# Edge work in four parts, mixing's sums and differences on TensorE, mirrored weights on ScalarE

### Which function is being tuned?

```python
# x: (32, 64, 128, 128) f32; weights1: (64, 64, 20, 20)
def dht_2d(x):                       # Hartley-like transform, normalised per plane
    f, ff = fftn(x), fftn(x[..., ::-1, ::-1])
    result = f.real - ff.imag
    norm = sqrt(sum(result * result))
    return result / norm             # 0 where norm is 0
def compl_mul2d(x1, x2):             # n: index k -> -k mod 20, both axes
    t1 = einsum('bixy,ioxy->boxy', x1, x2 + x2n)
    t2 = einsum('bixy,ioxy->boxy', x1n, x2 - x2n)
    return 0.5 * (t1 + t2)
x = x + idht_2d(pad(compl_mul2d(dht_2d(gn(x))[:, :, :20, :20], weights1)))   # gn: group norm
x = x + sobel_magnitude(gn(x))       # sqrt(gx*gx + gy*gy + 1e-8)
```

### Which lines change?

VectorE's edge work of a tile (two products, a sum, an addition) is issued in four parts, one in each of chunks 2 to 5 of the next tile. In mixing, TensorE forms sums and differences in PSUM with two new constant matrices, in nine folds; the scale is spread by TensorE too, and VectorE multiplies by it as it copies the folds out, into a layout with the mode as the slowest index. ScalarE mirrors weight piece 0 at the end of the first stage and piece 4 first in mixing; GpSimd mirrors piece 3 alone and forms no sums. In the last stage, half of GpSimd's clearing moves into steps 1 to 4, and one first-axis product of step 0 comes after that step's stencils.

```diff
-        "ident", "pair", "basis", "ones"]
+        "ident", "pair", "basis", "ones", "fold_sum", "fold_difference"]
+    m["fold_sum"] = np.kron(np.ones((2, 2)), np.eye(C))
+    m["fold_difference"] = np.kron(np.array([[1, -1], [1, -1]]), np.eye(C))
# first stage, ScalarE, after the last tile
+            act.wait_ge(w_in[0], 16)
+            flip(wmix, scaled_copy, 0).then_inc(flipped, 1)
             copy_modes(TILES - 1)
# first stage, VectorE
-                    if k == 2 and not is_first(i):
-                        edges(i - 1, 1 - par)
+                    if 2 <= k < 6 and not is_first(i):
+                        edges(i - 1, 1 - par, k - 2)
# mixing
-        operands = x_all[:, 0:B * 202].rearrange("p (q t m) -> p q t m", q=2, t=TILES)
+        operands = x_all[:, 0:B * 202].rearrange("p (m q t) -> p m q t", q=2, t=TILES)
+        FOLDS = TILES // 2 + 1
+        def folds(q, n):
+            half = slice(C * q, C * (q + 1))
+            bank = mix_ps[2 * (n % 2) + q][:].rearrange("p m b -> p (m b)")
+            src = grid[half]
+            (c0, m0), (c1, m1), (c2, m2) = halves()
+            if n < TILES // 2:
+                t = slice(2 * n, 2 * n + 2)
+                dst = bank[:, 0:360].rearrange("p (t a b) -> p t a b", t=2, b=MODES)
+                return [(dst, src[:, t, 1:H, :], True), (dst[:, :, :, 1:], src[:, t, m1[0], m1[1]], False),
+                        (dst[:, :, :, 0:1], src[:, t, m0[0], m0[1]], False)]
...
# mixing, GpSimd
-            weights(4)
+            weights(3)
             pool.wait_ge(pool_flipped, 1)
-            pool.wait_ge(scaled, 1)
-            pool.wait_ge(act_scaled, 1)
-            part(P, 0, 0).then_inc(parted_pool, 1)
-            pool.wait_ge(parted_pool, 1)
-            weights(3)
-            pool.wait_ge(pool_flipped, 2)
# mixing, TensorE
+            for n in range(FOLDS):
+                if n == 2:
+                    pe.wait_ge(scale_ready, 1)
+                    for q in range(2):
+                        half = slice(C * q, C * (q + 1))
+                        mm = nc.tensor.matmul(scale_ps[q], mat("fold_sum")[half], scale[half], start=True, stop=True)
+                    mm.then_inc(spread, 1)
+                if n >= 2:
+                    pe.wait_ge(fold_out, 2 * (n - 1))
...
+                for even, odd in zip(folds(0, n), folds(1, n)):
+                    done = []
+                    for q, (dst, src, start) in enumerate((even, odd)):
+                        done.append(nc.tensor.matmul(
+                            dst, mat("fold_sum" if start else "fold_difference")[C * q:C * (q + 1)], src,
+                            start=start, stop=not start, skip_group_check=True))
+                for q in range(2):
+                    done[q].then_inc(fold_pe[q], 1)
+            pe.wait_ge(fold_out, 2 * FOLDS)
+            pe.wait_ge(flipped, PIECES - 1)
+            pe.wait_ge(pool_flipped, 1)
# mixing, ScalarE
-            weights(0)
+            weights(4)
             act.wait_ge(root_in, 1)
             nc.scalar.activation(root, arg, ACT.Sqrt, scale=4.0 * NPIX).then_inc(rooted, 1)
-            act.wait_ge(scale_ready, 1)
-            for t in range(DVE_SCALED, TILES):
-                scaling = nc.scalar.activation(modes[:, t, :], modes[:, t, :], ACT.Copy, scale=scale[:, t:t + 1])
-            scaling.then_inc(act_scaled, 1)
             for n in (1, 2, 5, 6):
                 weights(n)
# mixing, VectorE: the scaling of modes and part(V, 1, 0), part(V, 0, 1), part(V, 1, 1) are gone
+            def scaled_fold(q, dst, src, t):
+                shape = [128, t.stop - t.start, dst.shape[1]]
+                return V.tensor_tensor(dst[:, :, q, t].rearrange("p m t -> p t m"), src,
+                                       scales[:, q, t].unsqueeze(2).to_broadcast(shape), ALU.mult)
+            for n in range(FOLDS):
+                for q in range(2):
+                    dve.wait_ge(fold_pe[q], n + 1)
...
+                    last.then_inc(fold_out, 1)
# last stage, GpSimd
-            for par in range(2):
-                nc.gpsimd.memset(coef_t[:, par, :, NB:PITCH], 0.0).then_inc(cleared, 1)
+            nc.gpsimd.memset(coef_t[:, 0, :, NB:PITCH], 0.0).then_inc(cleared, 1)
+            def clear(n):
+                nc.gpsimd.memset(coef_t[:, 1, 32 * n:32 * (n + 1), NB:PITCH], 0.0).then_inc(cleared, 1)
             def step(i, r):
+                if 1 <= at(i, r) <= 4:
+                    clear(at(i, r) - 1)
# last stage, TensorE
-                if not beyond(i, r + 3):
+                if not beyond(i, r + 3) and not before(i, r, 1):
                     first_axis(i, r + 3)
...
+                if before(i, r, 1):
+                    first_axis(i, r + 3)
```

More of the change, by code:

```diff
@@ L46 @@
 PIECES = C // WCH
-DVE_SCALED = 9
 WIDE = 8
@@ L157, in build @@
         w_in = [sem(f"w_in{n}") for n in range(PIECES)]
+        flipped = sem("w_flipped")
         def mat(name):
@@ L169, in build @@
             wmix = sb(mixing, "wmix", [128, C, MM])
-            pass1(nc, ps, sem, mat, x_p, w_i, mats, first, xbuf, modes, rows, late, small, bufs, wmix, w_in,
+            pass1(nc, ps, sem, mat, x_p, w_i, mats, first, xbuf, modes, rows, late, small, bufs, wmix, w_in, flipped,
                   mats_d, first_d, second_d)
-            mix(nc, sb, ps, sem, mat, x_p, x_all, xpad, modes, rows, late, small, wmix, w_in, mean1, corner, mscale,
-                x_in)
+            mix(nc, sb, ps, sem, mat, x_p, x_all, xpad, modes, rows, late, small, wmix, w_in, flipped, mean1, corner,
+                mscale, x_in)
         pass2(nc, sb, ps, sem, mat, x_p, out_p, mats, xpad, modes, group_rows(rows), corner, mscale, x_in)
@@ L218, in pass1_buffers, with pass1 @@
     return bufs
-def pass1(nc, ps, sem, mat, x_p, w_i, mats, first, xbuf, modes, rows, late, small, bufs, wmix, w_in,
+def pass1(nc, ps, sem, mat, x_p, w_i, mats, first, xbuf, modes, rows, late, small, bufs, wmix, w_in, flipped,
           mats_d, first_d, second_d):
@@ L379, in edges @@
                 pe.wait_ge(edge_in, (i + 1) * CHUNKS)
-                pe.wait_ge(edge_muled, i + 2)
+                pe.wait_ge(edge_muled, 2 * i + 4)
                 for a, flip in enumerate(("flip_half", "flip2_neghalf")):
@@ L459, in tile @@
                 act.wait_ge(pe_second, i + 1)
-                act.wait_ge(edge_muled, i + 1)
+                act.wait_ge(edge_muled, 2 * i + 2)
                 if is_first(i):
@@ L484, in tile, with scaled_copy @@
                     copy_modes(i - 1)
+            def scaled_copy(dst, src, sign):
+                return nc.scalar.activation(dst, src, ACT.Copy, scale=sign)
             for i in range(TILES):
                 tile(i, i % 2)
+            act.wait_ge(w_in[0], 16)
+            flip(wmix, scaled_copy, 0).then_inc(flipped, 1)
             copy_modes(TILES - 1)
@@ L492, in _ @@
             dve.sem_inc(mirrored, 2)
-            dve.sem_inc(edge_muled, 2)
+            dve.sem_inc(edge_muled, 4)
             dve.sem_inc(summed, 2)
@@ L497, in _, with edges @@
             nc.vector.tensor_copy(flips[:, 1, :], mat("flip2_neg")).then_inc(flips_ready, 1)
[L499 to L512, removed]
+            def edges(i, par, part):
+                if part < 2:
+                    if part == 0:
+                        dve.wait_ge(pe_edge, i + 1)
+                    nc.vector.tensor_tensor(edge_prod[:, :, :, part], edge[:, par, :, :, part],
+                                            edge_ps[:, part], ALU.mult).then_inc(edge_muled, 1)
+                elif part == 2:
+                    dve.wait_ge(edge_muled, 2 * i + 6)
+                    nc.vector.tensor_reduce(edge_sum[:], edge_prod[:].rearrange("p n b a -> p n (b a)"),
+                                            axis=AX.X, op=ALU.add).then_inc(edge_summed, 1)
+                else:
+                    dve.wait_ge(edge_summed, i + 1)
+                    dve.wait_ge(chunk_done, (i + 1) * CHUNKS)
+                    row = rows[:, 0, bass.ds(i, 1), :]
+                    nc.vector.tensor_tensor(row, row, edge_sum[:].unsqueeze(1), ALU.add).then_inc(tile_done, 1)
             def sums(i, k):
@@ L538, in tile @@
                         sums(i - 1, CHUNKS - 1)
-                    if k == 2 and not is_first(i):
-                        edges(i - 1, 1 - par)
+                    if 2 <= k < 6 and not is_first(i):
+                        edges(i - 1, 1 - par, k - 2)
             over_tiles(dve, tile)
             sums(TILES - 1, CHUNKS - 1)
-            edges(TILES - 1, 1)
+            for part in range(4):
+                edges(TILES - 1, 1, part)
             dve.wait_ge(stats_pe, TILES)
@@ L567, in mirrors, with flip, mix @@
     return [(d, m, 1.0) for d, m in halves()] + [(d, m, -1.0) for d, m in back] + [((both, both), (both, both), 1.0)]
-def mix(nc, sb, ps, sem, mat, x_p, x_all, xpad, modes, rows, late, small, wmix, w_in, mean1, corner, mscale, x_in):
+def flip(wmix, scaled_copy, n):
+    o = slice(n * WCH, (n + 1) * WCH)
```

(83 more changed lines are left out.)

### What did one profiled run look like?

How to read it: one execution, slowest core, us unless ns; L and a number is a source line. 1 busy time by engine, 2 the same in 40 slices (tenths; PEclk the granted TensorE clock), 3 DMA queues, 4 the chain that set the end, 5 groups by cost and what they waited for, 6 DMA issues and landing times.

```text
span 2261.3 us, 54772 instructions
## 1 busy us (share of the span) xinstructions
PE 2147.4 (95%) x20404; PEld 1564.9 (69%) x20404; DVE 1799.2 (80%) x2702; ACT 1960.1 (87%) x3688; POOL 1631.3 (72%) x931
## 2 busy tenths in 40 slices
PE   5999999999992789999999999999999999999998
PEld 4888888888882656666666666666666666666665
DVE  4888888888887558877877877877887887887777
ACT  5988889888884369899899899899899989989998
POOL 4777777677667257777777777777777777777776
PEclk9999999999996779999999999999999999999999
DMA  7777777777774216666566666666666666656664
GB/s 214 216 204 211 205 207 207 206 207 208 201 188 84 75 57 189 176 196 193 176 195 188 181 192 187 186 182 192 186 186 187 191 182 193 193 176 190 199 190 137
DMA packets 808226, 414.62 MB, mean 183 GB/s; under 512 B 20784, under 2 KB 807216, under 8 KB 807344
## 3 DMA queue, kind: packets, MB, share of 16 engines
q1 hardware_dynamic: 807984, 411.30, 63.5%
HBM read 277.00 MB, written 134.22 MB: 182 GB/s over the span
## 4 chain that ended last, share of the span: by engine, by line
PE 64%; DVE 0%; issue 0%; ACT 0%; POOLq 0%; POOL 0%; DVEq 0%; ACTq 0%
PE g_ps L1107 45%; PE y_ps L1099 10%; PE v_ps L1087 7%; PE v_ps L1075 1%; PE g_ps L1127 0%; DVE xbuf L1259 0%; DVE coef L1275 0%; POOLq L930 0%; POOL p_lo L1048 0%; ACT coef_t L1215 0%; PE y_ps L1127 0%; DVE g_ps L1265 0%; ACT g_ps L1180 0%; ACT p_hi L1161 0%; ACT g_ps L1186 0%
## 5 line engine op out<-in xcount | busy, mean ns | idle before, releaser
L1107 PE MATMUL g_ps<-p_hi,stencil 128*128 128x512 f32 x2048 | 851.2, 416 | 2.5 <-POOL p_lo L1048 2.5
L1048 POOL TENSOR_TENSOR p_lo<-pairs,p_hi 128x1032 fp32r<-128x1032 f32 x256 | 617.0, 2410 | 313.8 <-ACT p_hi L1161 313.8
L1107 PE MATMUL g_ps<-p_lo,stencil 128*128 128x512 f32 x2048 | 818.0, 399 | 0.0
L1107 PEld LDWEIGHTS g_ps<-p_hi,stencil 128*128 128x128 f32 x2048 | 386.9, 189 | 278.1 <-POOL p_lo L1048 143.4
L1265 DVE TENSOR_TENSOR g_ps<-gx,g_ps 128x512 f32<-128x512 f32 x512 | 350.5, 696 | 255.9 <-ACT g_ps L1180 255.2
L1043 POOL TENSOR_TENSOR pairs<-xbuf 128x1032 f32<-128x1032 f32 x256 | 488.1, 1907 | 33.5 <-DVE xbuf L1259 13.7
L1287 DVE SCALAR_TENSOR_TENSOR xbuf<-xbuf,rows,g_ps 128x256 f32<-128x256 f32 x1024 | 439.6, 478 | 38.2 <-ACT g_ps L1186 29.5
L1107 PEld LDWEIGHTS g_ps<-p_lo,stencil 128*128 128x128 f32 x2048 | 387.4, 189 | 81.9
L330 POOL TENSOR_TENSOR m_lo<-xbuf,m_hi 128x512 fp32r<-128x512 f32 x256 | 305.2, 1195 | 178.9 <-ACT m_hi L444 178.9
L1186 ACT ACTIVATE g_ps<-g_ps,rows 128x256 f32<-128x256 f32 x1024 | 408.1, 448 | 24.6 <-DVE g_ps L1265 6.0
L527 DVE TENSOR_REDUCE rows<-square 128x1024 f32 (+1 forms) x256 | 310.8, 1214 | 90.7 <-ACT square L476 88.6
(11 more groups left out here) (124 smaller groups left out, 2316.4 us busy)
## 6 DMA issues: line engine op xcount, KB each, us to landing
xbuf<-x SPq DMA_DIRECT2D x256, 512.0 KB, 5.2
xbuf<-x SPq DMA_DIRECT2D x512, 256.0 KB, 3.2
out<-xbuf SPq DMA_DIRECT2D x512, 256.0 KB, 2.9
wmix<-weights SPq DMA_DIRECT2D x8, 800.0 KB, 11.9
second_sb<-second SPq DMA_DIRECT2D x1, 1230.0 KB, 8.3
mats_sb<-mats SPq DMA_DIRECT2D x1, 704.0 KB, 6.5
first_sb<-first SPq DMA_DIRECT2D x1, 32.0 KB, 5.6
```

What stands on the lines that cost most here:

```text
L1048: nc.gpsimd.tensor_tensor(p_lo[:, r % 2, :, 0:W + 1], pairs[:, r % 2, :, 0:W + 1], p_hi[:, r % 2, :, 0:W + 1].bitcast(FP32), ALU.subtract) ...
L1107: mm = nc.tensor.matmul(g_ps[h][:, axis], stencil[:, m, :], p[:, r % 2, 4 * h:4 * h + 4, o:o + W], start=n == 0, stop=n == len(todo) - 1)
```

### What were the times without the change?

| what | before |
|---|---|
| median of three runs | 2263.78 us (2262.36 to 2263.88) |
| the profiled execution's own time | 2263.11 us |
| its span | 2261.3 us |
| PE, DVE, ACT, POOL busy | 95%, 80%, 87%, 72% |
| first stage ends, about | 682 us |
| mixing's products | 723.4 to 768.6 us |
| first transposes of the last stage | 799.6 us |
| granted clock 284.5 to 326 us, 710 to 740, 780 to 800 | 1.00, 0.72, 0.59 |
| PE busy, of 41.5 us from 284.5 us | 40.56 us |
| DVE's edge block at 281.8 us: products, sum, addition | 0.75, 0.69, 1.32 us |

### Did it help?

The kernel now needs 1.6% less time.

| what | before | after |
|---|---|---|
| median of four runs | 2263.31 us (2262.36 to 2263.88) | 2226.84 us (2225.13 to 2227.21) |
| ratio, 95% interval | | 0.9838 [0.9821, 0.9855] |
| span of the profiled execution | 2261.3 us | 2225.0 us |
| TensorE's first matmul to mixing's first VectorE copy | 659.7 us | 645.1 us |
| from there to the first product of mixing | 40.9 us | 24.9 us |

The kernel is 36.5 us faster, where 23 us was forecast; the time lies 1.2 us under the range. The lower five landmarks differ by 14.6, 16.0, 0.8, 0.6 and 4.4 us, which is, to the rounding, the 36.3 us between the spans and 0.2 us that the start took longer.

A forecast was written before the change was run, and what follows sets the result against it. Three stages in a row, each with its own limit, TensorE 98% busy in the first. First stage 8, mixing 12, last stage 3.5, less 0.5 for constants: 23 us gained, hence 2241 us, range 2228 to 2253.

The forecast's parts named there:

- matmul idle is only 9.2 us, so I book 8 us: First stage: spreading VectorE's edge block hides most of it; matmul idle in the 560 us stretch is 9.2 us, gain 8 us.
- four short parts that hide in some 0.6 us of slack each: First stage: the 2.8 us edge block, spread over four chunks with some 0.6 us VectorE slack each, mostly hides.
- Mixing: 12 us forecast: Mixing: TensorE forms the sums while VectorE drains them, so products start near 711 us instead of 723 us.
- the 8 to 20 us given: Mixing: the seven folds remaining once the scale is known at about 691 us take 8 to 20 us.
- Products: nothing booked: Mixing's products: same rate at granted clock 1.00 and 0.50, weights stay strided, so contiguous operands gain nothing.
- Last stage: 3.5 us forecast: Start of last stage: half the memset frees 2 us and the later first-axis product about 1.5 us.
- where 2 us was booked: Start of last stage: half of GpSimd's memset, beside which one VectorE scaling took 2.78 us, frees 2 us.
- where 1.5 us was booked: Start of last stage: the later first-axis product gains about 1.5 us.
- The longer load of constants: Constant load: being longer, it costs perhaps 0.5 us against the gain.
- The way to the other side: First stage: spread edge pieces stall TensorE in four chunks per tile, 30 us lost against 15 us saved, 2279 us; slower 0.04.

### Why was the prediction wrong, and where it was right?

The direction and the causes were right; the size was not: 23 us were forecast and 36.5 us measured.

**The main cause of the gain, and of the miss, is the first stage.** VectorE did a tile's edge work in one block of 2.8 us and fell behind with the products that TensorE's mirror product (its matmuls with `flips`) waits for, and the weight loads of TensorE, which sets the pace there, waited 0.4 and 0.95 us behind it in each tile. With the edge work alone spread over four chunks and all else as before, the kernel took 2246.8 us, 16.8 us less than the 2263.6 us measured beside it, and the first stage in the trace was 14.6 us shorter. With all of the change but that, it took 2243.5 us, 16.6 us more than with it.

**The step that failed: "matmul idle is only 9.2 us, so I book 8 us".** The stage gained 14.6 us. The mechanism was right and its size was wrong. The 9.2 us was the part of TensorE's idle time that the list of waits puts down to VectorE's product, it came from 560 us of a stage of 660 us, and it was rounded down. The stage less TensorE's busy time says more: 659.7 us less 644.4 us is 15.3 us of idle time before, and 645.1 us less 640.1 us is 5.0 us after. That is 10.3 us of the 14.6 us. The other 4.3 us was counted as busy time in the trace before, though both traces have the same 12096 matmul records; where in it, no run here shows. So the fall in idle time is less than the gain, too. The weight loads' waits, 22.7 us before and 7.6 us after from 100 to 640 us, fell by 15.1 us and came nearest; but that fall was not known beforehand.

**That no part may be longer than a chunk's slack was not needed.** The prediction leaned on four short parts that hide in some 0.6 us of slack each. Two parts, of 0.75 us and up to 1.4 us, gave 2226.6 us, the same as four.

**Mixing: 12 us forecast, 16.0 us measured.** The prediction took the time at which the scale (the factor on the modes, from their norms) is known from the trace before, 9.0 us after the start of mixing, and did not ask why it was so late. There GpSimd mirrored weights beside VectorE's chain of tiny steps, and two of these, of 16 elements a partition, took 2.46 and 3.20 us. In the changed kernel GpSimd's first piece has not landed by then; the steps took 0.19 and 0.17 us and the scale was known 5.8 us after the start. That is some 3 of the 4.0 us missed; what made the rest, no run separates. With the square root ahead of ScalarE's mirrors the kernel took 2226.4 us; when GpSimd was also given a piece that was there at once, it took 2229.2 us, the steps took 2.68 and 3.00 us, and the products started 3.8 us later than with GpSimd waiting. So GpSimd's work beside these steps is what stretched them. The Trainium skill, in "SBUF — State Buffer", section "SBUF: two separate sides", says that GpSimd and a VectorE instruction in some modes, or with two inputs from SBUF while GpSimd reads it, take one port pair in turn, for a whole instruction each. The trace agrees: the step of 3.00 us ended at 676.64 us, with the GpSimd instruction that ended at 676.61 us; the one of 2.68 us ended 0.5 us ahead of its GpSimd instruction, whose times the profile gives roughly. The folds (TensorE's sums and differences) were sized well: the seven behind the scale took TensorE 12.7 us, at granted clock 0.50 first and 1.00 from about 681 us, inside the 8 to 20 us given.

**Products: nothing booked, 0.8 us gained, and given back.** With the operands in the old layout the products took 45.7 us again instead of 44.9 us, but VectorE's copies were cheaper and the products began 1.2 us earlier: 2226.3 us, the same time.

**Last stage: 3.5 us forecast, 4.4 us measured.** With both halves of GpSimd's memset put back in front of the stage the kernel took 2228.4 us, and the stencils of step 3 came 2.6 us later, where 2 us was booked. The cause was read rightly: VectorE's scaling took 2.78 us beside GpSimd's memset and 0.50 us without it. With the first-axis product put back ahead of step 0's stencils it took 2227.4 us and step 3 came 0.7 us later, where 1.5 us was booked. The forecast left out TensorE's clock here: around step 0 it was granted at 0.50 for 13.7 us before, for 10.2 us in the changed kernel and for 13.7 us again with the product put back, so how much of the 0.7 us and of the 4.4 us is the order's and how much the clock's stays open. The longer load of constants, booked at 0.5 us against the gain, shows as 0.2 us, and the start varied by more than that among kernels with the same constants.

**The way to the other side did not come about.** The prediction's strongest case against the change was that the spread pieces stall TensorE in four chunks of a tile instead of one. The addition still took up to 1.4 us in its chunk, but from 100 to 640 us there were 13 waits of the weight loads instead of 38; spreading did not multiply the stalls.

### What carries over to other kernels?

Before pricing a stall of the engine that sets the pace, take its idle time as span less busy over the whole stage and hold it against the list of waits, that of its weight loads too. Here the list of matmul waits gave 9.2 us, span less busy 15.3 us and the weight loads' waits 22.7 us; the gain was 14.6 us, so the price needs a range that holds all three. A burst of work on an engine with slack need only be cut until that engine catches up before its next result is due: two pieces did it here. A chain of tiny VectorE steps on the critical path is worth keeping clear of GpSimd: two such steps went from 0.2 us to about 3 us each while GpSimd worked. And where the clock falls and rises between stages, look up its granted level in every trace that is compared, before a difference of 1 us is put down to an edit.

### What did the runs show of the hardware?

The products of mixing ran at 93 matmul records in 5 us at granted clock 1.00 and at 93 to 94 at 0.50 to 0.56, each with strided weights, and making the other operand contiguous shortened the whole of them by 1.7% (45.7 to 44.9 us): so TensorE's clock does not set their rate, and that operand's layout only this little of it.

The two folds ahead of the scale took 2.98 us at granted clock 1.00 and 4.39 us in another kernel, in which the clock fell to 0.50 at about 670 us; TensorE had the same work in front of them in both. An edit that added one product with a single column in each tile made the first stage 0.16 us a tile longer. Writing a fold with the mode slowest took VectorE 0.66 us a copy, with the mode fastest 0.46 us (2.62 and 1.85 us for four).
